# Expert tiles of a routed layer: the gate and up product made of split halves, two tiles ahead

### What is the reference?

```python
logits = x2 @ gate_w.T
probs = jax.nn.softmax(logits, axis=-1)
topk_vals, topk_idx = jax.lax.top_k(probs, TOP_K)          # TOP_K = 2
topk_vals = topk_vals / jnp.sum(topk_vals, axis=-1, keepdims=True)
...
gu = jnp.einsum('th,eih->eti', x2, w_gate_up)              # 512 -> 2 * 128, for each expert
g, u = jnp.split(gu, 2, axis=-1)
act = jax.nn.silu(g) * u
out_e = jnp.einsum('eti,ehi->eth', act, w_down)            # 128 -> 512
moe_out = jnp.einsum('eth,te->th', out_e, combine)
return (moe_out + shared_out).reshape(orig_shape)
```

### What does the change do?

The gate and up product of a tile becomes four split products, 12 matmuls in F32R. For each tile ScalarE casts the expert's gate and up weights (128 x 1024) to a high half, and VectorE subtracts that for the low half; the buffers lie in two chunks of acc. The turned rows are split likewise, ScalarE the high part, VectorE the low. Turns and halves are made two tiles ahead. TensorE's order is now: gate and up of tile i, place of the weights of tile i - 2, turn of activation i - 1, turn of rows i + 2, down of tile i - 2; VectorE copies the result of tile i - 3 out. Only the down product still takes its weights from a place held in a register of TensorE; ScalarE and VectorE now read that place too. The helper that the change calls:

```diff
--- before.py
+++ after.py
@@ -1005,7 +1005,10 @@
         sb = lambda n, shape, dt=F32: ctx.enter_context(nc.sbuf_tensor(n, shape, dt))
         ps = lambda n, shape, dt=F32: ctx.enter_context(nc.psum_tensor(n, shape, dt))
         rows = [sb(f"slot_rows{i}", [P, D]) for i in range(3)]
-        xT = [sb(f"slot_xT{i}", [P, KD, P]) for i in range(2)]
+        xT = [sb(f"slot_xT{i}", [P, KD, P], F32R) for i in range(2)]
+        xl = [nc.alloc_sbuf_tensor_at(f"slot_xl{i}", [P, KD, P], F32R, offset=m.wo_raw_at + (KD - 1 + i) * D * 4) for i in range(2)]
+        NG = KD * 2 * INTER
+        halves = [nc.alloc_sbuf_tensor_at(f"slot_weights{i}", [P, 2, NG], F32R, offset=m.acc_at + c * TPB * D * 4) for i, c in enumerate((0, 3))]
         silu, act, actT = ([sb(f"slot_{n}{i}", [P, INTER]) for i in range(2)] for n in ("silu", "act", "actT"))
         y = [sb(f"slot_y{i}", [P, D]) for i in range(2)]
         expert, number = sb("expert_number", [P, NE]), sb("tile_number", [P, TILES])
@@ -1086,6 +1089,12 @@
                     a.wait_ge(s.slot_gu, i - 1)
                 nc.scalar.copy(xT[i % 2][:], ps_x[:, i % 2]).then_inc(s.slot_xT, 1)
+            def weight_high(i):
+                w = a.value_load(weight_at[0:1, i:i + 1], min_val=0, max_val=(NE - 1) * NW)
+                if i >= 2:
+                    a.wait_ge(s.slot_gu, i - 1)
+                nc.scalar.copy(halves[i % 2][:, 0], m.experts[:, bass.ds(w, NG)]).then_inc(s.slot_wh, 1)
+
             def gate(i):
                 a.wait_ge(s.slot_gu, i + 1)
                 if i >= 2:
@@ -1098,12 +1107,20 @@
                     a.wait_ge(s.slot_down, i - 1)
                 nc.scalar.copy(actT[i % 2][:], ps_a[:, i % 2, 0:P]).then_inc(s.slot_actT, 1)
+            a.wait_ge(s.weight_at, 1)
+            a.wait_ge(s.experts_in, 16 * (LOADS + 2))
+            weight_high(0)
             turned(0)
+            weight_high(1)
+            turned(1)
             for i in range(TILES):
                 gate(i)
-                if i + 1 < TILES:
-                    turned(i + 1)
-                act_turned(i)
+                if i:
+                    act_turned(i - 1)
+                if i + 2 < TILES:
+                    turned(i + 2)
+                    weight_high(i + 2)
+            act_turned(TILES - 1)
         @block.vector
         def _(v):
@@ -1191,10 +1208,29 @@
                     v.wait_ge(s.y_out[i % 2], 16 * (i // 2))
                 nc.vector.tensor_copy(y[i % 2][:], ps_y[:, i % 2, :]).then_inc(s.slot_y, 1)
+            def weight_low(i):
+                w = v.value_load(weight_at[0:1, i:i + 1], min_val=0, max_val=(NE - 1) * NW)
+                v.wait_ge(s.slot_wh, i + 1)
+                nc.vector.tensor_tensor(halves[i % 2][:, 1], m.experts[:, bass.ds(w, NG)], halves[i % 2][:, 0], ALU.subtract).then_inc(s.slot_wl, 1)
+
+            def turned_low(i):
+                v.wait_ge(s.slot_xT, i + 1)
+                nc.vector.tensor_tensor(xl[i % 2][:], ps_x[:, i % 2], xT[i % 2][:], ALU.subtract).then_inc(s.slot_xl, 1)
+
+            v.wait_ge(s.weight_at, 1)
+            weight_low(0)
+            turned_low(0)
+            weight_low(1)
+            turned_low(1)
             for i in range(TILES):
                 product(i)
-                if i:
-                    result(i - 1)
+                if i >= 3:
+                    result(i - 3)
+                if i + 2 < TILES:
+                    turned_low(i + 2)
+                    weight_low(i + 2)
+            result(TILES - 3)
+            result(TILES - 2)
             result(TILES - 1)
             v.wait_ge(s.top_weight, 3)
@@ -1216,24 +1252,25 @@
             def turn(i):
                 pe.wait_ge(s.rows_in[i % 3], 16 * (i // 3) + 16)
                 if i >= 2:
-                    pe.wait_ge(s.slot_xT, i - 1)
+                    pe.wait_ge(s.slot_xl, i - 1)
                 for k in range(KD):
                     last = nc.tensor.transpose(ps_x[:, i % 2, k, :], rows[i % 3][:, k * P:(k + 1) * P], m.ident[:])
                 last.then_inc(s.slot_turned, 1)
-            def gate_up(i, w):
-                pe.wait_ge(s.slot_xT, i + 1)
+            def gate_up(i):
+                pe.wait_ge(s.slot_xl, i + 1)
+                pe.wait_ge(s.slot_wl, i + 1)
                 if i >= 2:
                     pe.wait_ge(s.slot_act, i - 1)
                 for k in range(KD):
-                    last = nc.tensor.matmul(ps_g[:, i % 2, 0:2 * INTER], xT[i % 2][:, k, :], m.experts[:, bass.ds(w + k * 2 * INTER, 2 * INTER)],
-                                            start=k == 0, stop=k == KD - 1)
+                    high, low = (halves[i % 2][:, h, k * 2 * INTER:(k + 1) * 2 * INTER] for h in range(2))
+                    last = split_product(nc, ps_g[:, i % 2, 0:2 * INTER], xT[i % 2][:, k, :], xl[i % 2][:, k, :], high, low, k == 0, k == KD - 1)
                 last.then_inc(s.slot_gu, 1)
             def turn_act(i):
                 pe.wait_ge(s.slot_act, i + 1)
-                if i >= 2:
-                    pe.wait_ge(s.slot_actT, i - 1)
+                if i:
+                    pe.wait_ge(s.slot_actT, i)
                 nc.tensor.transpose(ps_a[:, i % 2, 0:P], act[i % 2][:], m.ident[:]).then_inc(s.slot_aT, 1)
             def down(i, w):
@@ -1245,19 +1282,18 @@
             address = lambda i: pe.value_load(weight_at[0:1, i:i + 1], min_val=0, max_val=(NE - 1) * NW)
             turn(0)
             pe.wait_ge(s.weight_at, 1)
-            here = address(0)
-            pe.wait_ge(s.experts_in, 16 * (LOADS + 2))
-            for i in range(TILES):
-                gate_up(i, here)
-                if i + 1 < TILES:
-                    turn(i + 1)
-                if i:
-                    down(i - 1, past)
-                turn_act(i)
-                past = here
-                if i + 1 < TILES:
-                    here = address(i + 1)
-            down(TILES - 1, past)
+            turn(1)
+            for i in range(TILES + 2):
+                if i < TILES:
+                    gate_up(i)
+                if i >= 2:
+                    w = address(i - 2)
+                if 0 < i <= TILES:
+                    turn_act(i - 1)
+                if i + 2 < TILES:
+                    turn(i + 2)
+                if i >= 2:
+                    down(i - 2, w)
 def step_place(k):
@@ -1956,6 +1992,7 @@
         self.top_exp, self.top_weight = (sem(n) for n in "top_exp top_weight".split())
         self.slot_turned, self.slot_xT, self.slot_gu, self.slot_silu, self.slot_act = (sem(n) for n in "slot_turned slot_xT slot_gu slot_silu slot_act".split())
         self.slot_aT, self.slot_actT, self.slot_down, self.slot_y = (sem(n) for n in "slot_aT slot_actT slot_down slot_y".split())
+        self.slot_wh, self.slot_wl, self.slot_xl = (sem(n) for n in "slot_wh slot_wl slot_xl".split())
         self.split_gh, self.split_gl = (sem(n) for n in "split_gh split_gl".split())
         self.product_in, self.mask_in = (sem(n) for n in "product_in mask_in".split())
@@ -1987,6 +2024,7 @@
         self.top_at, self.top_gap = sb("top_at", [P, NT, 2]), sb("top_gap", [P, NT])
         self.pair_at, self.pair_weight = sb("pair_at", [P, NT * 2], U32), sb("pair_weight", [P, 2, NT])
+        self.wo_raw_at = base()
         self.wo_raw, self.router_raw = sb("wo_raw", [P, KD, D]), sb("router_raw", [P, KD, P])
         self.wo_h = at("wo_h", [P, KD, D], F32R, WO_H_AT)
         self.first_g, self.first_d = self.wo_raw[:, 0:2, :].rearrange("p k n -> p (k n)"), self.wo_raw[:, 2, :]
```

### What does the profiler show before the change?

One profiled execution on the slowest core, in us unless ns is written; L12 is line 12 of the kernel. 1 busy time (PEld: TensorE's weight loads), 2 busy tenths in 40 slices (PEclk: granted clock), 3 DMA queues, 4 the chain that ended last, 5 costly groups with the idle time before them and its releaser, 6 DMA issues. The chain is left out here.

```text
span 1338.9 us, 19892 instructions
## 1 busy us (share of the span) xinstructions
PE 1233.7 (92%) x7019; PEld 886.8 (66%) x7019; DVE 759.9 (57%) x1570; ACT 588.0 (44%) x1111; POOL 302.8 (23%) x328
## 2 busy tenths in 40 slices
PE   5889999999899789479999999989999999999997
PEld 4545555555345467356666678868888888888886
DVE  5577777777687288632222367496675525523313
ACT  2145655655566544223333246474543343442212
POOL 3313323323222133132222113150300320300100
PEclk9989999999899799679999999989999999999999
DMA  6251311411444224554444675235676565544562
GB/s 237 71 138 32 117 46 31 117 46 40 126 135 124 71 95 189 239 196 146 154 143 154 214 263 189 79 107 210 200 277 233 184 208 186 189 167 171 199 230 98
DMA packets 102512, 202.59 MB, mean 151 GB/s; under 512 B 12112, under 2 KB 52592, under 8 KB 99856
## 3 DMA queue, kind: packets, MB, share of 16 engines
q1 hardware_dynamic: 96096, 180.60, 39.4%
q0 software_dynamic: 6320, 20.71, 5.3%
HBM read 144.13 MB, written 56.89 MB: 150 GB/s over the span
## 5 line engine op out<-in xcount | busy, mean ns | idle before, releaser
L455 DVE TENSOR_REDUCE row_max<-ps_banks 128x1 f32<-128x512 f32 (+3 forms) x352 | 214.6, 638 | 72.9 <-PE ps_banks L615 70.9
L328 ACT ACTIVATE weightsT<-ps_banks 128x512 f32<-128x512 f32 (+1 forms) x352 | 183.0, 563 | 122.9 <-PE ps_banks L633 121.4
L614 PE MATMUL ps_banks<-k_stack,q_stack 96*128 96x256 bf16 (+3 forms) x512 | 140.2, 308 | 5.1 <-DMA k_stack<-k_stack 3.7
L633 PE MATMUL ps_banks<-q_stack,k_stack 98*128 98x256 bf16 (+3 forms) x512 | 130.0, 306 | 12.3 <-DMA q_stack<-maxT 7.6
L257 POOL TENSOR_SCALAR_AFFINE_SELECT weightsT<-weightsT 128x512 f32<-128x512 f32 x128 | 79.9, 636 | 235.5 <-ACT weightsT L328 235.5
L1762 DVE TENSOR_TENSOR act<-silu,ps_up 128x512 f32<-128x512 f32 x60 | 41.2, 686 | 152.2 <-PE ps_up L83 109.1
L1229 PE MATMUL slot_ps_g<-experts,slot_xT 128*128 x376 | 95.3, 397 | 7.7 <-issue 1.7
L615 PE MATMUL ps_banks<-causal,ident 128*128 128x128 bf16 x512 | 101.1, 223 | 0.0
L1601 ACT ACTIVATE silu<-ps_gate 128x512 f32<-128x512 f32 x60 | 35.9, 599 | 147.5 <-PE ps_gate L83 147.5
L81 PE MATMUL ps_gate<-xc,gate_up_h 128*128 128x512 f32 x236 | 94.7, 401 | 6.0 <-DVE gate_up_l L1645 6.0
L643 PE MATMUL ps_banks<-weightsT,v_pad 128*32 128x512 f32 (+3 forms) x1024 | 97.4, 453 | 1.1 <-POOL weightsT L257 1.1
(11 more groups left out here) (264 smaller groups left out, 2524.1 us busy)
## 6 DMA issues: line engine op xcount, KB each, us to landing
gate_up_h<-folded_g SPq DMA_DIRECT2D x33, 512.0 KB, 3.4
gate_up_l<-folded_g SPq DMA_DIRECT2D x33, 512.0 KB, 4.5
slot_y<-slot_y SPq DMA_DIRECT2D x47, 256.0 KB, 2.9
down_h<-folded_d SPq DMA_DIRECT2D x33, 256.0 KB, 2.7
down_l<-folded_d SPq DMA_DIRECT2D x33, 256.0 KB, 3.1
xc<-xnT SPq DMA_DIRECT2D x8, 1024.0 KB, 7.9
experts<-in_experts SPq DMA_DIRECT2D x10, 756.0 KB, 4.5
q_parts<-qkT_parts SPq DMA_DIRECT2D x48, 128.0 KB
```

The source lines that it names most:

```text
L328: nc.scalar.activation(weights(n, j)[:, hs[0]:hs[-1] + 1, 0:w], scoreT_bank(n, r)[:, 0:len(hs) * w].rearrange("p (h n) -> p h n", n=w), AC ...
L455: nc.vector.tensor_reduce(row_max[n % 2][:, at:at + (len(hs) - 1) * TPB + 1:TPB], score_bank(n, k)[:, 0:len(hs) * w].rearrange("p (h n) -> ...
L614: nc.tensor.matmul(out[:, o * w:(o + 1) * w], qs[n % BUF][0:KS, h, i * P:(i + 1) * P], ks[n % BUF][0:KS, 0:w], start=True, stop=False)
L633: last = nc.tensor.matmul(scoreT_bank(n, r)[:, o * w:(o + 1) * w], ks[n % BUF][0:KM, j * P:(j + 1) * P], qs[n % BUF][0:KM, h, j * P:T], st ...
```

### How long did it take before?

| what | before |
|---|---|
| time, median of 3 runs | 1347.0 us (1346.88 to 1349.91) |
| the profiled execution: time, span | 1340.62 us, 1338.9 us |
| TensorE busy over the span | 1233.7 us (92%) |
| VectorE, ScalarE, GpSimd busy | 759.9, 588.0, 302.8 us |
| first gate and up product of the expert stage | 579.7 us |
| first product of the stage behind it | 750.46 us |
| stretch 640 to 680 us: TensorE, VectorE, ScalarE busy | 38.47, 11.06, 13.23 us |
| granted clock in that stretch | 1.00 |

### Faster or slower?

Faster: a run takes 2.5% less time than it did.

The changed kernel took 1314.88 us (median of 4 runs, 1309.5 to 1318.04) against 1346.94 us (1346.31 to 1349.91): a ratio of 0.9754, with a 95% interval of 0.9717 to 0.9791. It is 32 us faster, and the forecast was 17.

A forecast was written before the change was run, and what follows sets the result against it. The prediction took TensorE as the expert stage's bound: a tile falls from 3.52 to 3.11 us, 3.16 with VectorE's gaps, saving 0.36 x 47 = 17 us, hence 1330 us, range 1323 to 1341.

The forecast's parts named there:

- twelve products take 1.41 us: Expert tile's gate and up product: twelve split products of 256 columns at 0.118 us each, as in the opening, make 1.41 us.
- this saves 0.41: Expert tile's gate and up product: 1.41 us in place of 1.82 us, 0.41 less than before.
- the other 1.70 us of a tile: Rest of TensorE's expert tile: 1.70 us stay as they are, so a tile takes 3.11 us.
- small gap: TensorE's expert tile: static addresses of the gate and up product may close a small gap; no size given.
- gap of its own: TensorE's expert tile: the address load, now right behind the gate and up product, may open one; no size given.
- The 0.05 us a tile: Expert tile: allowance for VectorE's gaps, bringing the tile to 3.16 us.
- 2.90 us of VectorE's work: VectorE's work in an expert tile with the new halves: 2.90 us, just under 3.11, before waits and the address's register load.
- The prediction's slower case: Expert tiles: VectorE bounds with 0.8 us of waits, 3.7 us a tile, kernel about 1356 us; slower given 0.07.
- the chain from turn to cast to subtraction: Expert stage: rows and halves are made two tiles ahead, so this chain should fit; no size given.
- First tile and drain: Expert stage's ends, put at even: halves start 0.6 us later, drain holds one more product, first tile gets shorter.

### Why was the prediction wrong?

The main cause of the 32 us is two gains of about equal size in each of the 47 expert tiles, which fell from 3.52 to 2.82 us: a stall of TensorE of 0.38 us went, and the gate and up product got 0.32 us shorter. The prediction had the second alone, gave a part of it back to VectorE, and so came to 1330 us where 1314.88 were measured, under its range of 1323 to 1341. With both gains, 47 x 0.70 us off 1347, its sum would have given 1314 us.

- That twelve products take 1.41 us held: they start 0.1175 us apart, like the products of the same form at the kernel's opening. That this saves 0.41 was a little too much: the 1.82 us read from the timeline for the float32 product held some 0.09 us of the stall. The first pass of a tile is recorded for 0.48 us where the others have 0.38, and its weights begin to load only 0.01 us before it, so I read its start as that of an instruction which still waits. With the stall gone the float32 product takes 1.73 us, so the split saves 0.32.
- That the other 1.70 us of a tile stay as they are is the step that failed. They became 1.41. Before, the place of the next tile's weights was read into a register right behind the turn of the activation, which waits for VectorE; the load took 0.30 us and its register work 0.17, and TensorE ran dry meanwhile. The prediction said that a "small gap" may close and put no number on it, though two rows of the kernel before, 0.40 us apart at 662.51 and 662.91, for a turn that needs 0.11, showed it. The busy time hid it: TensorE's 38.47 of 40 us leave 0.13 us a tile, a third of the stall, since recorded durations of matmuls overlap. With nothing changed but this load, moved to right behind the gate and up product, the kernel took 1331.31 us, 15 us less than before, at 3.18 us a tile. With the new order and the float32 product it took 1328.83 us, at 3.14.
- That the address load, right behind the product, may open a gap of its own did not come true: it stands behind 12 queued products, and the tile's parts sum to 2.82 us with nothing between them.
- The 0.05 us a tile that the prediction added for VectorE's gaps came to nothing, and its own figures gave no reason for it: 2.90 us of VectorE's work lay under a tile of 3.11. The 2.90 was a good estimate. VectorE's four operations record 0.28 + 0.68 + 0.68 + 1.22 = 2.86 us a tile, more than the tile lasts, but neighbours overlap by about 0.08 us: 37.07 us busy in 40 is 2.61 a tile. With the weights' halves left out for 45 of the tiles, so that VectorE was busy for 22 us in 40, the kernel took 1317.41 us and a tile 2.81, so VectorE does not set the pace. The prediction's slower case, VectorE as the bound at 3.7 us a tile, did not come either.
- That the chain from turn to cast to subtraction fits because it is two tiles ahead held. The new order was a condition of the gain: with the split product in the old order, rows turned one tile ahead and the address load in its old place, a tile took 3.64 us and the kernel 1354.5 us, slower than before.
- First tile and drain were put at even, and about 1 us went there: 47 x 0.70 is 32.9 us, and the stage gained 31.9. From the end of the last gate and up product to the first product of the next stage it took 4.49 us before (745.97 to 750.46) and 5.91 after (717.47 to 723.38).

The Trainium skill, FP8 and Floating Point Precision, TensorE Precision Notes, says of a true float32 product that it takes four passes through the array. The traces agree in size, though they record two passes for each: 1.73 us for four float32 products of 256 columns is 0.43 each, and an F32R product of as many columns takes 0.1175, a factor of 3.7. Three of those in place of one float32 product are 0.35 us against 0.43.

### What carries over to other kernels?

Before pricing a shorter product, add up the distances of starts over one period on the bounding engine, and not its busy time: what the sum leaves over is a stall (0.38 of 3.52 us here), and a reorder may be worth as much as the new arithmetic. Put a register load for a dynamic address behind a long run of queued products rather than behind an instruction that waits for another engine: here that alone took the kernel from 1346.16 to 1331.31 us. If an operand is split on the way, price the longer chain through the other engines, and move its stages ahead in the same change: with the split product in the old order the kernel took 1354.5 us.

### What was not expected of the hardware?

A TensorE register load of 0.30 us, with 0.17 us of register work behind it, cost 0.34 us a tile more in one place of the program than in another. TensorE's recorded matmul starts do not always keep the pace of the work: in the changed kernel the first gate and up product of a tile, right behind the down product, is recorded 0.35 us early (the second starts 0.47 us behind it, the others 0.117 apart). VectorE's recorded durations can sum to more than the period (2.86 in 2.82 us) while it still waits 0.20 us in each.
